# Rebuilding the routing gap between attention and the expert layers of an early-fusion block

## The diff under test

The tokens of two chunks are made on ScalarE once the last scores are there, in the time of the last value products. TensorE takes the last tile's share of the token mean directly from `Z`, `rstd2` and `nmr2`, in place of GpSimd's sum in `acc`. The router's bias goes in as a product, and the token mean and the bias are negated. The top two are taken from the scaled weights, ahead of the second softmax instead of behind it (which leaves their order as it is); SyncE reads the two expert numbers of the first batch item from `top_i` itself, and the copy to `route_i` follows behind the first loads. The first expert's `W1` is loaded and split in two halves, the `b1` loads go ahead of the second `W1`, the GELU's table is loaded ahead by a dummy call, the high half of the first `W2` is made on GpSimd, and `b1` and the routing weights are read where they are, with no copies.

```diff
             sp.wait_ge(r_v, TOP_AT)
+            first = [sp.value_load(top_i[0:1, k:k + 1].bitcast(I32), min_val=0, max_val=NE - 1) for k in range(TOPK)]
+            for half, done in ((0, w1_half), (1, w1_in[0])):
+                f = slice(half * F // 2, (half + 1) * F // 2)
+                sp.dma_start(w1_raw[:, 0, :, f], W1[bass.ds(first[0], 1)].rearrange("o (h p) f -> p (o h) f", p=P)[:, :, f]
+                             ).then_inc(done, 16)
+            for k, e in enumerate(first):
...
+                    sp.dma_start(b1_sb[:, k * FQ:(k + 1) * FQ],
...
+            sp.dma_start(w1_raw[:, 1], W1[bass.ds(first[1], 1)].rearrange("o (h p) f -> p (o h) f", p=P)
+                         ).then_inc(w1_in[1], 16)
...
             sp.dma_start(route_i[:], top_i[:, 0:TOPK].bitcast(I32)).then_inc(r_idx, 16)
...
+            pool.wait_ge(r_v, TOP_AT + 9)
+            pool.wait_ge(w2_in, 16 * TOPK)
+            for k in range(TOPK):
+                pool.tensor_scalar(w2_at(w2_hi, 0, k), w2_at(w2_raw, 0, k), route_w[:, k:k + 1], None, ALU.mult
+                                   ).then_inc(w2_hid, 1)
...
-            act.wait_ge(nmr2_done, NB * NT)
-            act.wait_ge(acc_done, NB * NT)
-            for j in range(TC):
-                make_x2s(0, 0, j)
+            act.wait_ge(s_ready, NB * NT)
+            act.wait_ge(nmr2_done, NT)
+            for c in range(2):
+                for j in range(TC):
+                    make_x2s(0, c, j)
...
+            act.activation(small[:, 15, 0:1], half_neg[0:NB, 0:1], ACT.Gelu)
+            act.wait_ge(w1_half, 16)
+            act.activation(w1_hi[:, 0, :, 0:F // 2], w1_raw[:, 0, :, 0:F // 2], ACT.Copy).then_inc(w1h_hid, 1)
+            act.wait_ge(w1_in[0], 16)
+            act.activation(w1_hi[:, 0, :, F // 2:F], w1_raw[:, 0, :, F // 2:F], ACT.Copy).then_inc(w1_hid, 1)
             split_w1(0, 1)
-            split_w2(0)
...
             dve.wait_ge(r_pe, 2)
-            rlink(dve.tensor_tensor(sm(0), ps[0:NB, 1, 0:NE], br_row[:], ALU.add))
-            rlink(dve.reduce_max(small[:, 9, 2:3], sm(0), AX_X))
-            rlink(dve.tensor_scalar(small[:, 9, 0:1], small[:, 9, 2:3], -1.0, None, ALU.mult))
+            rlink(dve.tensor_reduce(small[:, 9, 0:1], ps[0:NB, 2, 0:NE], AX_X, ALU.min))
...
+            rlink(dve.tensor_scalar(sm(5), ps[0:NB, 3, 0:NE], float(S) / CAPACITY, 1.0, ALU.mult, ALU.max))
+            rlink(dve.reciprocal(sm(0), sm(5)))
+            rlink(dve.tensor_tensor(sm(3), sm(2), sm(0), ALU.mult))
+            rlink(dve.max(sm(6), sm(3)))
+            rlink(dve.max_index(top_i[:], sm(6), sm(3)))
...
+            low_xf(0, 1, 0)
+            dve.memset(st3[:, 0, :], 0.0).then_inc(h_lod, 4)
...
+            dve.wait_ge(w1h_hid, 1)
+            dve.tensor_tensor(w1_lo[:, 0, :, 0:F // 2], w1_raw[:, 0, :, 0:F // 2],
+                              w1_hi[:, 0, :, 0:F // 2].bitcast(F32), ALU.subtract).then_inc(w1h_lod, 1)
+            dve.wait_ge(w1_hid, 1)
+            dve.tensor_tensor(w1_lo[:, 0, :, F // 2:F], w1_raw[:, 0, :, F // 2:F],
+                              w1_hi[:, 0, :, F // 2:F].bitcast(F32), ALU.subtract).then_inc(w1_lod, 1)
+            low_h(0, 0, 0)
             low_w1(0, 1)
-            take_b1(0, 0)
-            take_b1(0, 1)
+            for f in range(1, 4):
+                low_h(0, 0, f)
+            dve.wait_ge(ld_ffn, 32)
             sum_b2(0)
             low_w2(0, 0)
             low_w2(0, 1)
-            dve.memset(st3[:, 0, :], 0.0).then_inc(h_lod, 4)
-            for f in range(4):
-                low_h(0, 0, f)
...
+            last, rl = NB * NT - 1, LASTR
             turn_x2(0, 0, 0)
+            pe.wait_ge(br_neg, 1)
+            pe.matmul(ps[0:NB, 2, 0:NE], ones[0:1, 0:NB], br_row[0:1, :], start=True, stop=False)
+            pe.wait_ge(o_done, last + 1)
             turn_x2(0, 0, 1)
-            pe.wait_ge(acc_done, NB * NT)
-            sum_tokens(NB - 1).then_inc(r_pe, 1)
+            pe.wait_ge(acc_done, last)
+            pe.wait_ge(nmr2_done, last + 1)
+            for h in range(DH):
+                col = ps[:, h, NB - 1:NB]
+                pe.matmul(col, acc[:, NB - 1, h * P:(h + 1) * P], ones[:, 0:1], start=True, stop=False)
+                pe.matmul(col, Z[0:rl, last, h * P:(h + 1) * P], rstd2[0:rl, last:last + 1], start=False, stop=False)
+                m = pe.matmul(col, ones[0:rl, :], nmr2[0:rl, last:last + 1], start=False, stop=True)
+            m.then_inc(r_pe, 1)
...
+                    if m == 0 and f == 0:
+                        pe.wait_ge(w1h_lod, 1)
+                    elif m == 0 and f == 2:
+                        pe.wait_ge(w1_lod, 1)
```

More of the change, by code:

```diff
@@ L74, in build @@
         ident = sb("ident", [P, P])
-        one_col = sb("one_col", [P, 1])
+        ones = sb("ones", [P, P])
         half_neg = sb("half_neg", [P, TC])
@@ L101, in build @@
         bt_row = sb("bt_row", [P, D], F32, wl)
-        ones = sb("ones", [P, P], F32, wl)
         imp = sb("imp", [P, 2, SIDE, 2, PD], F32R, wl)
@@ L143, in build @@
         w2_lo = sb("w2_lo", [P, 2 * TOPK, FQ, D], F32R, ff)
-        w2_hi = sb("w2_hi", [P, 2 * TOPK, FQ, D], F32R, ff)
         x2s = sb("x2s", [P, NC, TC, D], F32, ff)
@@ L148, in build @@
         small = sb("small", [NB, 16, NE], F32, ff)
-        ones_r = sb("ones_r", [NB, P], F32, ff)
         top_i = sb("top_i", [NB, NE], U32, ff)
@@ L154, in build @@
         beta_row = sb("beta_row", [P, D], F32, ff)
+        w2_hi = sb("w2_hi", [P, 2 * TOPK, FQ, D], F32R, ff)
         h_hi = sb("h_hi", [P, HR, CW], F32R, ff)
@@ L161, in build @@
         b1_sb = sb("b1_sb", [P, NB * TOPK * FQ], F32, ff)
-        b1_cur = sb("b1_cur", [P, NF], F32, ff)
-        w_cur = sb("w_cur", [P, TOPK], F32, ff)
         b2_sum = sb("b2_sum", [P, D], F32, ff)
@@ L241, in build @@
         acc_done = sem("acc_done")
-        r_ones = sem("r_ones")
+        br_neg = sem("br_neg")
+        w1_half = sem("w1_half")
+        w1h_hid = sem("w1h_hid")
+        w1h_lod = sem("w1h_lod")
         r_pe = sem("r_pe")
@@ L254, in build @@
         w2_lod = sem("w2_lod")
-        cur_b1 = sem("cur_b1")
-        cur_w = sem("cur_w")
         b2_half = sem("b2_half")
@@ L354, in patch_views @@
                      src[:, b]) for b in range(4)]
+        TOP_AT = 9
         block = ctx.enter_context(nc.Block())
@@ L379, in _ @@
             sp.dma_start(wr_sb[:], Wr.rearrange("(h p) e -> p h e", p=P)).then_inc(ld_rows, 16)
-            sp.wait_ge(x2s_ready, TC)
+            sp.wait_ge(x2s_ready, 1)
             sp.dma_start(gamma_row[:], gamma.partition_broadcast(P)).then_inc(ld_ffn, 16)
             sp.dma_start(beta_row[:], beta.partition_broadcast(P)).then_inc(ld_ffn, 16)
-            sp.wait_ge(r_v, 16)
+            sp.wait_ge(r_v, TOP_AT)
+            first = [sp.value_load(top_i[0:1, k:k + 1].bitcast(I32), min_val=0, max_val=NE - 1) for k in range(TOPK)]
[4 more added lines that the diff above has]
+            for k, e in enumerate(first):
+                with nc.allow_non_contiguous_dma("an expert's bias laid on partitions"):
+                    sp.dma_start(b1_sb[:, k * FQ:(k + 1) * FQ],
+                                 b1[bass.ds(e, 1)].rearrange("o (q p) -> p (o q)", p=P)).then_inc(b1_in, 16)
+            sp.dma_start(w1_raw[:, 1], W1[bass.ds(first[1], 1)].rearrange("o (h p) f -> p (o h) f", p=P)
+                         ).then_inc(w1_in[1], 16)
+            for k, e in enumerate(first):
+                sp.dma_start(w2_at(w2_raw, 0, k), W2[bass.ds(e, 1)].rearrange("o (q p) d -> p (o q) d", p=P)
+                             ).then_inc(w2_in, 16)
+            for k, e in enumerate(first):
+                sp.dma_start(b2_raw[:, k], b2[bass.ds(e, 1)].rearrange("o d -> (o d)").partition_broadcast(P)
+                             ).then_inc(b2_in, 16)
             sp.dma_start(route_i[:], top_i[:, 0:TOPK].bitcast(I32)).then_inc(r_idx, 16)
@@ L403, in load_experts @@
                                  ).then_inc(b2_in, 16)
-            load_experts(0)
             def load_behind(b):
@@ L440, in _ @@
             pool.memset(ones[:], 1.0).then_inc(c_zero, 1)
-            pool.memset(one_col[:], 1.0)
             pool.memset(half_neg[:], -0.5).then_inc(c_zero, 1)
@@ L487, in ln2_sum @@
                 pool.tensor_scalar(nm, mv2[0:r, j, 0:1], rs, -1.0, ALU.mult, ALU.mult).then_inc(nmr2_done, 1)
+                if t == NB * NT - 1:
+                    return
                 wait_apart(pool, nmr2_done, t + 1)
@@ L495, in _ @@
             pool.wait_ge(ld_rows, 16 * 3)
+            pool.tensor_scalar(br_row[:], br_row[:], -1.0, None, ALU.mult).then_inc(br_neg, 1)
             for c in range(NC):
@@ L523, in make_x2b @@
                                        ).then_inc(x2b_ready, 1)
-            pool.memset(ones_r[:], 1.0).then_inc(r_ones, 1)
             pool.wait_ge(ld_ffn, 32)
+            pool.wait_ge(r_pe, 1)
             for j in range(TC):
@@ L631, in split_w2 @@
             def split_w2(b):
```

(98 more changed lines are left out.)

## What the kernel has to compute

```python
h = concat([patches(x) @ W.T + b + pos, txt], axis=1)       # B=8, S=1024+77 tokens, D=256
h = h + attention(layernorm(h))                             # one head, 256 wide
x = layernorm(h)                                            # input of the expert block
...
logits = mean(x, axis=1) @ Wr + br                          # one row of 8 logits per batch item
routing_weights = softmax(logits)
capacity = float(ceil(N * 1.25 / E))
expected_loads = routing_weights.sum(axis=0) * (N / B)      # sum over all 8 batch items
scale = where(expected_loads > capacity, capacity / expected_loads, 1.0)
routing_weights = softmax(routing_weights * scale)
top_w, top_i = top_k(routing_weights, 2); top_w = softmax(top_w)
y = sum over the two experts e of top_w[e] * (gelu(x @ W1[e] + b1[e]) @ W2[e] + b2[e])   # F=512
out = h + (layernorm(y + x) * gamma + beta)
```

## Baseline

| | before |
|---|---|
| median of 3 runs | 1159.78 us (1158.37 to 1161.21) |
| profiled execution's own time | 1163.29 us |
| its span in the trace | 1161.0 us |
| PE busy | 1110.4 us, 96% |
| DVE / ACT / POOL busy | 890.0 / 542.1 / 460.8 us |
| PE busy, DMA share, granted clock from 710 to 715 us | 0.00 us, 0.00, 0.70 |
| the same from 720 to 725 us | 0.20 us, 0.00, 0.50 |
| the same from 730 to 735 us | 2.15 us, 1.00, 0.50 |
| the same from 750 to 755 us | 5.00 us, 0.00, 1.00 |

### Its profile

The page is one execution under the profiler, slowest core; times in us unless marked ns, Lnnn a source line. Parts: engine busy times, 40 slices in busy tenths (PEclk is TensorE's granted clock), DMA queues, the critical chain, the costliest instruction groups (busy, mean ns, idle before and its releaser), DMA issues.

```text
span 1161.0 us, 21809 instructions
## 1 busy us (share of the span) xinstructions
PE 1110.4 (96%) x8062; PEld 1100.6 (95%) x8062; DVE 890.0 (77%) x2296; ACT 542.1 (47%) x1129; POOL 460.8 (40%) x795
## 2 busy tenths in 40 slices
PE   6689999999999999999999995699999999999998
PEld 6689999999999999999999995699999999999998
DVE  5857787777778877777777553488888888888885
ACT  3224333433443334343334332666666666666752
POOL 4324333343334443343333323344544454444541
PEclk9689999999999999999999996799999999999999
DMA  5000000000000000000000000503030312303000
GB/s 163 1 1 1 1 1 2 1 1 1 1 1 1 1 1 1 1 1 1 1 2 1 1 1 9 164 24 99 28 104 19 108 35 89 101 31 98 28 26 26
DMA packets 39146, 34.28 MB, mean 30 GB/s; under 512 B 12467, under 2 KB 34691, under 8 KB 39043
## 3 DMA queue, kind: packets, MB, share of 16 engines
q1 hardware_dynamic: 39043, 32.91, 9.1%
HBM read 23.88 MB, written 9.02 MB: 28 GB/s over the span
## 4 chain that ended last, share of the span: by engine, by line
PE 93%; DVE 2%; DMA 1%; SPq 1%; ACT 1%; issue 1%; POOL 0%; DVEq 0%; ACTq 0%
PE ps L1170 44%; PE ps L1239 20%; PE ps L1390 18%; PE ps L1109 9%; DMA posb<-in_L_tok_pos 1%; PE ps L1176 1%; PE ps L1177 1%; DMA b_sb<-in_L_ffn_b 0%; PE ps L1258 0%; DVE xn L788 0%; SPq L370 0%; SPq L365 0%; DVE w_lo L960 0%; POOL Z L475 0%; DVE vf L804 0%
## 5 line engine op out<-in xcount | busy, mean ns | idle before, releaser
L1239 PE MATMUL ps<-V_hi,PT_hi 128*128 128x256 f32 (+3 forms) x648 | 183.9, 284 | 0.0
L1239 PE MATMUL ps<-V_lo,PT_hi 128*128 128x256 f32 (+3 forms) x648 | 183.7, 284 | 0.0
L1239 PE MATMUL ps<-V_hi,PT_lo 128*128 128x256 f32 (+3 forms) x648 | 183.7, 283 | 0.0
L583 ACT ACTIVATE probs<-ps,smax 128x1101 f32<-128x1101 f32 (+1 forms) x72 | 85.0, 1180 | 191.5 <-DVE smax L840 191.5
L1390 PE MATMUL ps<-w_hi,h_hi 128*128 128x256 f32 (+1 forms) x576 | 165.9, 288 | 0.0
L1390 PE MATMUL ps<-w_lo,h_hi 128*128 128x256 f32 (+1 forms) x576 | 162.2, 282 | 0.0
L1390 PE MATMUL ps<-w_hi,h_lo 128*128 128x256 f32 (+1 forms) x576 | 161.9, 281 | 0.0
L677 ACT ACTIVATE gel<-ps,b_cur 128x384 f32<-128x384 f32 (+1 forms) x192 | 106.4, 554 | 99.9 <-PE ps L1170 85.1
L1170 PE MATMUL ps<-xT_hi,G_hi 128*128 128x368 f32 (+1 forms) x432 | 150.1, 347 | 1.3 <-DVE G_lo L825 1.3
L983 DVE TENSOR_TENSOR h_lo<-gel,h_hi 128x384 fp32r<-128x384 f32 (+1 forms) x192 | 119.3, 661 | 32.5 <-ACT h_hi L680 31.9
L1170 PE MATMUL ps<-xT_lo,G_hi 128*128 128x368 f32 (+1 forms) x432 | 143.7, 333 | 0.0
(11 more groups left out here) (177 smaller groups left out, 2877.5 us busy)
## 6 DMA issues: line engine op xcount, KB each, us to landing
w_raw<-in_L_ffn_W SPq DMA_DIRECT2D x32, 512.0 KB, 5.4
out<-yb SPq DMA_DIRECT2D x64, 128.0 KB, 1.7
b_raw<-in_L_ffn_b SPq DMA_DIRECT2D x16, 128.0 KB, 6.0
img<-in_x SPq DMA_DIRECT2D x2, 784.0 KB, 5.3
posb<-in_L_tok_pos SPq DMA_DIRECT2D x1, 1024.0 KB, 9.0
Z<-in_txt SPq DMA_DIRECT2D x1, 616.0 KB
out<-yb SPq DMA_DIRECT2D x8, 77.0 KB
wq_sb<-in_L_attn_Wq SPq DMA_DIRECT2D x1, 256.0 KB, 6.3
```

Source lines behind the costliest of these rows:

```text
L583: act.activation(probs[0:r, 0:S].rearrange("p (a b) -> p a b", b=SW), scores[0:r], ACT.Exp, bias=smax[0:r, j, 2:3], scale=SCALE, accum_out ...
L1239: m = pe.matmul(ps[0:r, OB, 0:D], PT[0:kr, kt, 0:r], v_at(V, b, kt, kr), start=(n == 0), stop=(n == 3 * NT - 1))
```

## Forecast, written ahead of the run

TensorE was taken to bound the kernel on both sides of the gap, a serial chain inside it. Savings of 3 + 1.4 + 1.8 + 2 + 2, about 10 us, gave 1149.5 us, range 1146.5 to 1153.5.

## Timing with the edit

Run time went down by 1.1%.

| | before | after |
|---|---|---|
| median beside one another | 1160.49 us (1158.37 to 1164.99, 4 runs) | 1148.41 us (1146.40 to 1151.14, 4 runs) |
| ratio | | 0.9891, 95% interval 0.9860 to 0.9922 |
| profiled execution: own time, span | 1163.29, 1161.0 us | 1149.25, 1147.1 us |
| end of the last value product, in the span | 709.63 us | 707.64 us |
| counted from there: scaled token means | 8.5 us | 5.55 us |

The kernel became 1.1% faster. Of the 13.9 us between the two spans 2.0 us are of this kind, and 11.9 us lie behind the last value product.

What follows compares the result with a forecast made beforehand.

Steps and rivals of the forecast that it cites:

- the serial routing chain: Inside the gap a serial chain, not TensorE, bounds the kernel; what leaves the chain leaves the time, about 10 us.
- The token means come 3 us earlier: Last tile's sums: with tokens ready and TensorE summing, scaled means at about 715.2 us instead of 718.13, 3 us earlier.
- The chain from the means to the expert numbers loses 1.4 us: Means to expert numbers, 5.3 us: dropping the second exponential and some small operations saves about 1.4 us.
- The index copy leaves the path whole, 1.8 us: Behind the expert numbers: the index copy of 1.78 us leaves the path whole, 1.8 us in the sum.
- The halves of W1 bring 2 us: Ahead of the first expert product: halving W1 halves splits of 1.06 and 1.23 us, shortens the first transfer; about 2 us.
- The new order behind the first product brings 2 us: First expert product to steady stream, 9.7 us: GELU's queue wait and 1.28 us table load go; new chain leaves 2 us.
- Then the steady stream of products follows, unchanged work: Behind the gap: unchanged work on TensorE; copies removed from later batches were off its path, so no saving there.
- The slower way, small b1 loads that hold the second W1 by over 10 us: b1 loads delay second W1 and GELU by over 10 us, half clock through 48 products, about 1163 us; slower 0.03.
- The first blocks began at the half clock: Behind the first expert product: the four first blocks run longer at the half clock; no separate size given.

## Looking back

### Why the prediction was right, and where its sum was not

The prediction named 1149.5 us with a range of 1146.5 to 1153.5, and 1148.41 us was measured. **The main cause is the one that it named:** the serial routing chain on which TensorE stood idle became shorter. From the end of the last value product to the first product of the second layer it took 43.0 us before and 30.6 us after, 12.3 us less. Of these, 8.2 us lie ahead of the first product with an expert's weights (8.2 were forecast), 2.6 us between it and the fifth column block (2 were forecast), and 1.5 us in the 48 products behind that, where nothing was forecast. From the second layer on the prediction expected no change; there the first batch item gives 2.5 us back and the seven later ones win 2.1 us. Together that is the 11.9 us saved from the last value product to the end. So the chain was right, and the total is near in part by luck: the three terms that the sum left out, 1.5, 2.1 and -2.5 us, add up to no more than 1.1.

Step by step:

- *The token means come 3 us earlier.* Right: 8.5 to 5.55 us after the last value product, and with the early tokens and TensorE's sum undone alone the end came 3.0 us later.
- *The chain from the means to the expert numbers loses 1.4 us.* A little more: 5.26 to 3.51 us in the traces, 1.75 us. It was not undone alone, so its worth at the end is argued and not shown.
- *The index copy leaves the path whole, 1.8 us.* Right: with the copy put back alone the first product came 1.6 us and the end 2.0 us later.
- *The halves of W1 bring 2 us.* This step fails at its end. With W1 loaded and split whole the first expert product came 1.8 us later, as sized, but the stretch from the means to the end stayed the same, 433.6 us beside 433.9, in the one run made. Behind the first product the time is set by W2: its load, its high half, its low half, and the GELU's low halves that stand behind them on VectorE. GpSimd had W2's high half ready 22.4 us after the means in both kernels. An earlier first product that leaves W2 where it is only waits there.
- *The new order behind the first product brings 2 us.* Undersized. The traces show 9.66 to 7.04 us from the first product to the fifth block, 2.6 us. But with that order undone (no early table load, W2's halves and the b2 sum ahead of the first GELU, W2's high half on ScalarE) the end came 5.9 us later, because the GELU then waits for W2, b2, the low halves of W2 and the 1.28 us table load. The saving could not be read off as a difference of two stages: in that kernel the first product still starts 8.2 us earlier than in the kernel before, but the fifth block only 4.1 us earlier. Without the new order half of the other savings would have been lost in this queue, and the undone parts therefore do not add up to the total.
- *Then the steady stream of products follows, unchanged work.* Wrong three times. First, the 48 products from the fifth block to the second layer took 10.1 us before and 8.6 us after. Before, the granted clock had risen and fell again behind the 3.81 us for which TensorE waited for the first GELU: it was 0.78 from 740 to 745 us and 0.88 from 745 to 750, which by these two figures is an estimated 1.7 us of full speed lost. In the changed kernel it was 1.00 all through. In the kernel with the old order put back, where that wait was 7.2 us, the 48 products took 10.6 us. Second, the high half of the first W2 went from ScalarE to GpSimd, where it takes 6.24 us in place of 2.18. The first batch item's turn through the second layer takes 54.62 us; with that one step put back on ScalarE, behind the first GELUs, it takes 51.80 us and the end comes 2.4 us earlier. Third, the change moves the 128x128 tile of ones, `w2_hi` and with them others to new places in SBUF. The kernel before with only the tiles placed so takes 51.78 us per batch item in place of 52.11, at the same clock and with TensorE busy throughout; over the seven items that follow the first that is 2.1 us.
- *The slower way, small b1 loads that hold the second W1 by over 10 us.* It did not come about: the second W1 was being split 5.3 us after its load was issued, and TensorE waited 0.43 us for it.

The granted clock fell first at the token sums, products of one column from 700 to 705 us, and was 0.50 (1.2 GHz) from 720 to 725 us in both kernels, after TensorE had stood nearly idle. The first blocks began at the half clock in both, as foreseen.

What stays open: which tile's new place shortens the products, and by what means; which piece of the order behind the first product carries how much of the 5.9 us; and what the clock alone is worth, since no run changed it by itself.

### What to carry to other kernels

When a serial gap is shortened, follow each load to its own consumer. What leaves the common path (here the means and the index) counts in full, while what brings forward only the first consumer is taken back by the next one, here W2. A wait just ahead of a long stream of products can cost more than its own length, here an estimated 1.7 us behind a wait of 3.81: look at the granted clock of the stretch behind it. Before work is moved to an idle engine, look at its duration there and at what waits for it. And compare the steady state of two profiles even where nothing was meant to change: the same work in a shorter stretch, 51.78 us in place of 52.11, showed nearly a fifth of the gain lying outside the gap.

### What the runs showed of the hardware

- The place of tiles in SBUF changed TensorE's rate without any wait showing. From the start of a product with `w2_lo` to the start of the next one it took 120.0 ns before and 117.6 ns in the kernel before with only the tiles placed as after (means over the 144 products of two batch items each), at a granted clock of 1.00. The other two products of the second layer gained 1.2 and 1.1 ns, and the three together make up the 0.33 us per batch item. The 384-column products of the first layer took 176.6 ns in both.
- VectorE can be slower beside GpSimd, but is not always: a multiplication of a 128x256 tile by a scalar took 1.10 us at GpSimd's split of W2 in the changed kernel, 0.35 us without it, and 0.34 us beside the same split in two kernels, with the tokens made late and with the index copy put back, in which it came at another moment of the split. The Trainium skill, "SBUF — State Buffer", section "Who interferes with whom", says that GpSimd shares a pair of SBUF ports with VectorE, and that against a VectorE instruction in a mode that uses both of its port pairs the one that issues first holds the shared pair for its whole instruction, while the other fully blocks. The trace agrees that the two can hold each other up; it shows no block of that length (two VectorE operations, of 1.22 and 1.27 us, began and ended within one GpSimd instruction of 2.9 us), and it does not tell whether VectorE's operations ran in such a mode.
- The table load of the GELU took 1.28 us and the GELU began 0.02 us after it, at 736.28 us, in the kernel with the old order behind the first product put back. The Trainium skill, "ScalarE: Activation LUTs", section "What ACT_TABLE_LOAD costs", states 1283 ns for the load and 1380 ns more for a drain. The first agrees with the trace; the second does not show in it, nor in the changed kernel, where the load began 0.02 us behind the instruction ahead of it and the next one 0.01 us behind the load.
